# Spread weight refills, whole-quarter read-back, key operands by GpSimd, filler products, GpSimd sort and split, row maxima ahead of batch 1's latents

## What was changed

Layer 0: the weight refills of pairs 12 to 23 are issued two for every three pairs; the scatters take two turns throughout, so four arrays are left; tokens lie in the arrays in another order, so that a quarter is read back by one DMA with a longer run for each partition; the separate read of two arrays goes. Layer 1: three of group 0's operand loads (the keys') go out from GpSimd's queue; batch 1's latents, queries, keys and values are made between the first units; ScalarE keeps batch 1's queries and keys in fp32, and GpSimd splits them during steps 1 to 16, with the stores at step 20; the sort's chain of small operations moves from VectorE to GpSimd, the copies around it to ScalarE; affinities of batch 0 are computed before its units; the experts' variance is worked out from the first one's instead of from statistics. TensorE gets filler products (`keep_going`, results unused). Not shown below: renamed semaphores and banks, the index arithmetic for the new order of rows, an activation table load placed by hand as a dummy SiLU, the rest of the sort's chain on GpSimd (the same steps as before, a reduction taken in halves, about 35 operations), and smallW's three copies, now on GpSimd.

```diff
-    THIRD = 18
-
-    def turn_of(p):
-
-        return p % 3 if p < THIRD else p % 2
-
-    def turns_before(p, i):
-
-        return sum(1 for q in range(p) if turn_of(q) == i)
...
-        NACC, LATE = 6, 4
+        NACC = 4
...
-        acc_t = acc_rows.rearrange("(a t p) d -> p a t d", p=P, a=NACC)
+        acc_t = acc_rows.rearrange("(a p t) d -> p a t d", p=P, a=NACC)
...
-            eng.wait_ge(s_stk[g % 3], 16 * 7 * (g // 3 + 1))
+            if g == 0:
+                eng.wait_ge(sm["s_stkq"], 48)
+            eng.wait_ge(s_stk[g % 3], 16 * (7 * (g // 3 + 1) - (0 if g % 3 else 3)))
...
-                sp.wait_ge(sm["s_h"], p - RING + 1)
+                sp.wait_ge(sm["s_h"], 3 * (p - RING) // 2 + 1)
                 sp.dma_start(w1r[:, p - RING, :, :], w1_v[:, 8 * p:8 * p + 8, :]).then_inc(s_w1[p - RING], 16)
-
-            sp.wait_ge(s_sc[2], 16 * turns_before(NP, 2))
-            for j in range(2):
-                sp.dma_start(accs2[:, j, :, :], acc_t[:, LATE + j, :, :]).then_inc(sm["s_acc2"], 16)
             for i in range(2):
-                sp.wait_ge(s_sc[i], 16 * turns_before(NP, i))
+                sp.wait_ge(s_sc[i], 16 * (NP // 2))
             sp.wait_ge(sm["s_h"], NP)
             for c in range(4):
                 b, t4 = chunk(c)
-                for j in range(LATE):
-                    sp.dma_start(accs[:, b, j, t4, :], acc_t[:, j, 4 * c:4 * c + 4, :]).then_inc(s_x[c], 16)
+                sp.dma_start(accs[:, b, :, t4, :], acc_t[:, :, 4 * c:4 * c + 4, :]).then_inc(s_x[c], 16)
...
-                    for side in range(2):
+                    for side in range(2 if g else 1):
...
-            store_parts(1)
...
+                if n == 20:
+                    store_parts(1)
...
-                i = turn_of(p)
-                if turns_before(p, i):
-                    pool.wait_ge(s_sc[i], 16 * turns_before(p, i))
+                if p >= 2:
+                    pool.wait_ge(s_sc[p % 2], 16 * (p // 2))
                 pool.indirect_dma_start(out=acc_rows,
                                         out_offset=bass.IndirectOffsetOnAxis(ap=s_idx[:, p:p + 1], axis=0),
                                         in_=xg[:, p, :], in_offset=None,
-                                        compute_op=ALU.add).then_inc(s_sc[i], 16)
+                                        compute_op=ALU.add).then_inc(s_sc[p % 2], 16)
...
+            pool.wait_ge(sm["s_x1"], 4)
+            pool.wait_ge(sm["s_scr"], 16 * 6)
+            for x in range(3):
+                rows = slice(3 * DH * x, 3 * DH * x + 3 * DH)
+                pool.dma_start(stack(1, 0)[rows, :, :].rearrange("p j t -> p (j t)"),
+                               k_scr[0, :, 0].rearrange("y d n -> d y n")).then_inc(sm["s_stkq"], 16)
+            def split_late(i, stage):
+                side, c = SPLITS[1][i]
+                cols, n = split_cols(c), nth_split(1, side, c)
+                hi, mid, low = [parts[1][side][:, st, cols] for st in range(3)]
+                rest = late_qk[:, side, cols]
+                if stage == 0:
+                    if i == 0:
+                        pool.wait_ge(sm["s_scr"], 16 * 6)
+                    pool.wait_ge(sm["s_qk"], i + 1)
+                    pool.tensor_copy(hi, rest).then_inc(sm["s_hi"], 1)
+                if stage == 1:
+                    pool.wait_ge(sm["s_hi"], n)
+                    pool.tensor_tensor(rest, rest, hi, ALU.subtract).then_inc(sm["s_rest"], 1)
+                if stage == 2:
+                    pool.wait_ge(sm["s_rest"], n)
+                    pool.tensor_copy(mid, rest).then_inc(sm["s_mid"], 1)
+                if stage == 3:
+                    pool.wait_ge(sm["s_mid"], n)
+                    pool.tensor_tensor(low, rest, mid, ALU.subtract).then_inc(sm["s_lo"], 1)
...
+            def sort_tokens():
+                pool.wait_ge(sm["s_rkc"], 1)
+                for k in range(4):
+                    if k:
+                        pool.wait_ge(sm["s_rs"], 2 * k)
+                    src = cum[:, (k - 1) % 2, :, :] if k else rank[:, 1, :, :]
+                    sh, dst = 1 << k, cum[:, k % 2, :, :]
+                    pool.tensor_copy(dst[:, 0:sh, :], src[:, 0:sh, :]).then_inc(sm["s_rs"], 1)
+                    pool.tensor_tensor(dst[:, sh:NT, :], src[:, sh:NT, :], src[:, 0:NT - sh, :], ALU.add).then_inc(sm["s_rs"], 1)
...
+                pool.wait_ge(sm["s_rs"], 29)
+                pool.tensor_copy(pos[:, :], pos_f[:, :]).then_inc(sm["s_te"], 1)
...
+            sort_tokens()
...
+                if 1 <= n <= 16:
+                    split_late((n - 1) // 4, (n - 1) % 4)
...
+            def keep_going(bank, n):
+
+                for _ in range(n):
+                    nc.tensor.matmul(bank, identb[:, :], causal_row[:, 0:512], start=True, stop=True)
...
-            def sum_early(c):
-
+            def sum_up(c):
+                b, t4 = chunk(c)
                 if c == 3:
                     pe.wait_ge(sm["s_bte"], 3)
-                if c == 0:
-                    pe.wait_ge(sm["s_acc2"], 32)
-                for j in range(2):
-                    nc.tensor.matmul(sum_bank(c), ident[:, :], accs2[:, j, 4 * c:4 * c + 4, :].rearrange("p t d -> p (t d)"),
-                                     start=(j == 0), stop=False)
-
-            def sum_late(c):
-                b, t4 = chunk(c)
-                pe.wait_ge(s_x[c], 16 + 16 * LATE)
-                for j in range(LATE):
+                pe.wait_ge(s_x[c], 32)
+                for j in range(NACC):
                     last = nc.tensor.matmul(sum_bank(c), ident[:, :], accs[:, b, j, t4, :].rearrange("p t d -> p (t d)"),
-                                            start=False, stop=(j == LATE - 1))
+                                            start=(j == 0), stop=(j == NACC - 1))
                 last.then_inc(sm["s_sum"], 1)
 
+            keep_going(pS[:, 1, 0:512], 8)
             for c in range(NC):
-                sum_early(c)
-            for c in range(NC):
-                sum_late(c)
+                sum_up(c)
+                keep_going(pS[:, 1, 0:512], (6, 4, 4, 4)[c])
...
+            for t in range(0, BT, 2):
+                affinities(t)
             turn_tokens(1)
-            make_latents(1)
-            make_q(2)
-            make_q(3)
...
                 if u == 1:
+                    make_latents(1)
+                if u == 2:
+                    make_q(2)
+                    make_q(3)
+                if u == 3:
                     make_k(2)
+                if u == 4:
                     make_k(3)
+                if u == 5:
                     make_v(1)
-                if 0 <= u - AFF0 < NT // 2:
-                    affinities(2 * (u - AFF0))
-                if u == AFF0 + 9:
+                if 6 <= u < 6 + BT // 2:
+                    affinities(BT + 2 * (u - 6))
+                if u == AFF0 + 10:
                     count_earlier()
             turn_m(0)
+            pe.wait_ge(sm["s_v1e"], NC)
             for u in range(NU, units_before(0)):
+                keep_going(pM[:, :], 3)
                 unit(u)
+            keep_going(pM[:, :], 2)
...
-            def sum_counts(k):
-
-                if k:
-                    dve.wait_ge(sm["s_rt"], 5 + 2 * k)
-                else:
-                    dve.wait_ge(sm["s_rkc"], 1)
-                src = cum[:, (k - 1) % 2, :, :] if k else rank[:, 1, :, :]
-                sh, dst = 1 << k, cum[:, k % 2, :, :]
-                nc.vector.tensor_copy(dst[:, 0:sh, :], src[:, 0:sh, :]).then_inc(sm["s_rt"], 1)
-                nc.vector.tensor_tensor(dst[:, sh:NT, :], src[:, sh:NT, :], src[:, 0:NT - sh, :], ALU.add).then_inc(sm["s_rt"], 1)
...
-            def experts_stats(b):
-
-                for t in range(b * BT, b * BT + BT):
-                    dve.wait_ge(sm["s_xn"], NT + t + 1)
-                    nc.vector.bn_stats(stats[:, t, :], xn[:, t, :]).then_inc(sm["s_st"], 1)
-                ln_var(2, range(b * BT, b * BT + BT), 0 if b == B - 1 else None)
-
-            def take_rest(b, side, c):
-
-                n = nth_split(b, side, c)
-                side_, cols = split_cols(side, c)
-                dve.wait_ge(sm["s_hi"], n)
-                nc.vector.scalar_tensor_tensor(qk_mem[:, side_, cols], (q_bank, k_bank)[side](c), bcol1[:, side:side + 1],
-                                               parts[side][:, 0, cols], ALU.add, ALU.subtract).then_inc(sm["s_rest"], 1)
-
-            def take_low(b, side, c):
-
-                n = nth_split(b, side, c)
-                side_, cols = split_cols(side, c)
-                dve.wait_ge(sm["s_mid"], n)
-                nc.vector.tensor_tensor(parts[side][:, 2, cols], qk_mem[:, side_, cols], parts[side][:, 1, cols],
+            def experts_stats():
+
+                dve.wait_ge(sm["s_rstd"], 20)
+                nc.vector.tensor_tensor(newt[:, :], mv[:, :, 1], rstd[:, :], ALU.mult).then_inc(sm["s_lnb"], 1)
+                dve.wait_ge(sm["s_lnb"], 1)
```

(150 more changed lines are left out.)

142 lines of the change are left out of this document (59 added, 83 removed).

## The computation

```python
def _L0_ffn_ref(x, Wr, W1, b1, W2, b2):
    vals, idx = jax.lax.top_k(logits.T, cap)          # 48 experts x 64 tokens
    ...
    out = jnp.zeros_like(xf).at[idx.reshape(-1)].add(y.reshape(-1, D))
def _L1_attn_ref(x, Wq, bq, Wkd, bkd, Wku, bku, Wo, bo):
    q = (x @ Wq + bq).reshape(B, T, H, D)
    kv_latent = jax.nn.gelu(x @ Wkd + bkd, approximate=False)
    lat = kv_latent[..., :L] + kv_latent[..., L:]
    kv = lat @ Wku + bku
    ...
    attn = jnp.where(causal, attn, -jnp.inf)
    attn = jax.nn.softmax(attn, axis=-1)
def _L1_ffn_ref(input_features, centroids, ln_g, ln_b, w1, b1, w2, b2):
    eid = jnp.argmax(x @ centroids.T, axis=-1)
    ...
    # tokens of expert e: relu(layernorm(x) @ w1[e] + b1[e]) @ w2[e] + b2[e]
```

## Where the time went without the edit

| What | Value |
|---|---|
| median of 3 executions | 579.61 us (578.99 to 581.58) |
| profiled execution, its own time | 581.79 us |
| its span in the trace | 580.1 us |
| busy PE (TensorE) | 503.1 us, 87% of the span |
| busy DVE (VectorE) | 400.2 us, 69% |
| busy ACT (ScalarE) | 316.5 us, 55% |
| busy POOL (GpSimd) | 146.5 us, 25% |
| mean granted TensorE clock | 0.921 of full speed |

### Profiler output for the unedited kernel

The page is one execution under the profiler, slowest core; times in us unless marked ns, Lnnn a source line. Parts: engine busy times, 40 slices in busy tenths (PEclk is TensorE's granted clock), DMA queues, the critical chain, the costliest instruction groups (busy, mean ns, idle before and its releaser), DMA issues. The chain is left out here.

```text
span 580.1 us, 10112 instructions
## 1 busy us (share of the span) xinstructions
PE 503.1 (87%) x3366; PEld 266.9 (46%) x3366; DVE 400.2 (69%) x1162; ACT 316.5 (55%) x641; POOL 146.5 (25%) x175
## 2 busy tenths in 40 slices
PE   3979989899948867867999999999999999999882
PEld 2647777665523333612335445455454454554321
DVE  7589553266700884998788888888888888874135
ACT  2445556556501663432576766666666566666673
POOL 3000036556850000102642021020120210211772
PEclk9999999999958967555899999999999999999996
DMA  4999996397379149820113012021030120000112
GB/s 128 247 138 235 275 287 161 92 279 159 37 173 253 37 154 277 268 94 16 35 49 94 11 41 75 17 80 38 14 103 10 27 89 15 15 10 9 28 47 72
DMA packets 106024, 60.76 MB, mean 105 GB/s; under 512 B 30378, under 2 KB 100292, under 8 KB 104772
## 3 DMA queue, kind: packets, MB, share of 16 engines
q1 hardware_dynamic: 100724, 54.86, 37.4%
q0 software_dynamic: 5248, 5.25, 5.1%
HBM read 42.68 MB, written 17.39 MB: 104 GB/s over the span
## 5 line engine op out<-in xcount | busy, mean ns | idle before, releaser
L1742 ACT ACTIVATE qk_mem<-pT 128x512 f32<-128x512 f32 (+3 forms) x320 | 146.1, 493 | 108.5 <-PE pT L936 105.4
L1421 DVE CUSTOM_DVE_ANT_0 pS<-pS,causal_row 128x640 f32<-128x640 f32 (+7 forms) x256 | 188.8, 779 | 21.9 <-PE pS L914 20.5
L914 PE MATMUL pS<-w1r 72*128 72x512 bf16 (+3 forms) x384 | 102.8, 359 | 9.8 <-DVE negm L1421 6.4
L936 PE MATMUL pT<-w1r 75*128 75x512 bf16 (+3 forms) x320 | 103.6, 337 | 4.9 <-ACT qk_mem L1742 2.0
L586 POOL TENSOR_SCALAR_AFFINE_SELECT qk_mem<-qk_mem 128x512 f32<-128x512 f32 x64 | 42.7, 667 | 213.0 <-ACT qk_mem L1742 187.8
L951 PE MATMUL pM<-qk_mem,xnT 128*32 128x512 f32 (+3 forms) x768 | 82.7, 502 | 7.4 <-DVE w2s L1497 4.1
L936 PEld LDWEIGHTS pT<-w1r 75*128 75x128 bf16 x320 | 32.6, 102 | 54.0 <-ACT qk_mem L1742 36.8
L914 PEld LDWEIGHTS pS<-w1r 72*128 72x128 bf16 x384 | 36.3, 105 | 40.0 <-DVE negm L1421 20.3
L534 POOL DMA_INDIRECT mem<-xn_rows,g_idx x24 | 23.1, 962 | 83.1 <-DVE s_idx L1279 72.3
L548 POOL DMA_INDIRECT acc_rows<-mem,s_idx x24 | 37.1, 1547 | 23.6 <-DMA acc_rows<-mem,s_idx 9.9
L1421 DVE DVE_READ_ACCUMULATOR2_ANT negm<- 128x1 f32 x256 | 35.8, 140 | 0.0
(11 more groups left out here) (292 smaller groups left out, 758.7 us busy)
## 6 DMA issues: line engine op xcount, KB each, us to landing
w1r<-in_L_ffn_W_dram SPq DMA_DIRECT2D x24, 512.0 KB, 6.8
acc_rows<-mem SPq DMA_DIRECT2D x6, 1024.0 KB, 10.2
w1r<-q_scr SPq DMA_DIRECT2D x24, 192.0 KB
w1r<-k_scr SPq DMA_DIRECT2D x24, 192.0 KB
w1r<-acc_rows SPq DMA_DIRECT2D x16, 256.0 KB, 5.0
w2s<-in_L_ffn_W_dram SPq DMA_DIRECT2D x4, 768.0 KB, 12.8
mem<-in_L_ffn_w_dram SPq DMA_DIRECT2D x1, 2048.0 KB, 12.0
mem<-in_L_ffn_w_dram SPq DMA_DIRECT2D x8, 256.0 KB, 6.5
```

What stands on the lines that cost most here:

```text
L914: last = nc.tensor.matmul(pS[:, u % 2, at:at + w], stack(0, g)[0:KQ, h, qt * P:qt * P + P], stack(1, g)[0:KQ, h, k0:k0 + w], start=True, s ...
L936: nc.tensor.matmul(bank, stack(1, g)[0:KM, j, kt * P:kt * P + P], stack(0, g)[0:KM, j, q0:q0 + cols], start=True, stop=True).then_inc(sm[" ...
L1421: last = nc.vector.tensor_tensor_reduce(row, row, causal_row[:, S - keys:S], 1.0, -3.0e38, ALU.add, ALU.max, negm[:, j + h, qt:qt + 1])
L1742: nc.scalar.activation(pr1[:, n % 2, j, 0:cols], pT[:, j % 2, 0:cols], ACT.Exp, scale=SC1).then_inc(sm["s_e1"], 1)
```

## Measured

Change in run time: +2.1%.

| What | Before | Changed |
|---|---|---|
| median, same chip | 580.6 us (578.99 to 589.95, 4 runs) | 592.38 us (589.48 to 595.54, 4 runs) |
| ratio of the changed kernel to before | | 1.0214 (95% interval 1.0141 to 1.0286) |
| profiled execution, span | 581.79 us, 580.1 us | 592.87 us, 591.1 us |
| mean granted clock, profiled | 0.921 | 0.915 |

The change makes the kernel slower, where 569 us was forecast. On another chip the same kernel stood at 1.0147 (1.0067 to 1.0228) of the kernel before.

What follows compares the result with a forecast made beforehand. Serial stretches between 160 and 270 us, before attention, were taken to bound the kernel, with VectorE the limit up to the split maxima. Terms -4 - 2 - 7 + 2 = -11 us gave 569 us, range 561 to 578 us.

Steps and rivals of the forecast that it cites:

- end of layer 0's scatters: Layer 0, scatters trailing to 171.30 us: without the early read of two accumulator arrays and with refills spread, they end 6 us earlier.
- read-back and sums, with the fillers between them: Layer 0's quarter sums on TensorE: one DMA per quarter gives back perhaps 1 us, filler products between quarters cost 3 us.
- last SiLU of the sums to the first unit (second DMA queue): First unit waits for stacked operands until 223.80 us; two queues issuing them instead of one save 2 us.
- first unit to the split maxima: To 262.92 us, VectorE-limited: it loses 13 us of work, but TensorE may become the limit, so 7 us is counted.
- first steps of the attention: GpSimd has token scatters, selections and batch 1's splits in one queue; selections hold up the weighted sums, costing 2 us.
- The forecast's way to the other side: GpSimd's sort ends after the first scores, delaying the first selection 10 us; splits slow 16 steps: about 583 us; slower 0.09.

## Afterwards

### Why the prediction was wrong

The forecast was a gain of 11 us; the trace shows a loss of 11.0 us. Stage by stage (us, plus is longer):

| Step | forecast | trace |
|---|---|---|
| end of layer 0's scatters | -6 | +3.1 |
| read-back and sums, with the fillers between them | +2 | +1.8 |
| last SiLU of the sums to the first unit (second DMA queue) | -2 | +0.8 |
| first unit to the split maxima | -7 | -3.2 |
| split maxima to the first score | no term | +3.6 |
| first steps of the attention | +2 | +4.8 |

**The step that failed, and the main cause as far as the runs show it: two turns of scatters instead of three.** Each of the 24 adding scatters waits for the earlier one of its turn. The forecast gave the loss of the third turn no term, and looked for the gain in the early read that goes. Scatters that should have ended 6 us earlier ended 3.1 us later, 9.1 us of the 22 us between forecast and trace. The first and the 12th scatter (start us, us, engine, line, operation; idle before), in the kernel before and then in the changed one:

```profile
119.62 1.62 POOL L548 DMA_INDIRECT acc_rows<-mem,s_idx  x1 [7.53 <-DVE mem L1320]
...
144.52 1.54 POOL L548 DMA_INDIRECT acc_rows<-mem,s_idx  x1 [0.30 <-issue]
```

```profile
119.11 1.65 POOL L543 DMA_INDIRECT acc_rows<-mem,s_idx  x1 [8.61 <-DVE mem L1342]
...
141.83 1.56 POOL L543 DMA_INDIRECT acc_rows<-mem,s_idx  x1 [2.91 <-DMA acc_rows<-mem,s_idx]
143.69 1.56 POOL L543 DMA_INDIRECT acc_rows<-mem,s_idx  x1 [0.31 <-issue]
148.21 1.56 POOL L543 DMA_INDIRECT acc_rows<-mem,s_idx  x1 [2.96 <-DMA acc_rows<-mem,s_idx]
150.07 1.56 POOL L543 DMA_INDIRECT acc_rows<-mem,s_idx  x1 [0.30 <-issue]
```

In the changed kernel two go out, then a pause until one has landed. From 116 to 150 us these waits are 11.9 us, and 3.8 us in the kernel before, whose third turn bridges them. It is the stretch in which the weight refills load the DMA engines (busy share 0.84 from 120 to 145 us, 0.39 from 150 to 158 us). From the first to the 12th scatter the three traces with three turns take 24.5 to 25.0 us, the eight with two turns 30.5 to 32.1 us: with and without fillers, with the refills spread or at once (30.5 us). Behind the 12th the missing early read makes up 2.5 us, although two turns still hold the pace at one scatter every 2.02 us, against 1.85 us in the kernel before while nothing held it up. Issuing the refills at once moved the last scatter by 0.3 us, so spreading them neither helped nor hurt; the waits of 11.9 us fell to 6.2 us there while the 12th scatter started only 0.6 us earlier, so the starts say more than the waits.

In the times, two turns put into the kernel before, with the last two arrays empty but still read early, made it 1.0113 (1.0024 to 1.0201) of its time, 6.6 us. In the other direction, with the fillers out of both, three turns brought the changed kernel from 1.0118 (1.0051 to 1.0184) to 0.9993 (0.9948 to 1.0038) of the kernel before, 7 us; the medians of all runs, 590.69 us of six and 586.80 us of twelve, differ by 3.9 us. Beside them, taking only the fillers out moved the median by 1.9 us. How much of the loss the turns make is still not settled: the delay in the trace is 3.1 us, and at a like clock the kernel with three turns was not the faster one (585.71 us at 0.908 with two; 587.31 to 592.57 us at 0.909 with three).

The Trainium skill, "DMA: Bandwidth & Descriptors", section "Anatomy of one DMA — SWDGE (gpsimd) path", says that a DMA's fixed cost lies mostly in its completion, which can be long where the target is HBM. These scatters add into HBM, and the trace has 3.2 us at the least and 3.4 us as the median from issue to landing; it does not show how that divides.

**The fillers: half seen.** Fillers are products whose results nobody uses, put into TensorE's queue to keep its clock up. The forecast counted 3 us for those between the sums, and that was right: ScalarE's four SiLUs take 13.3 us from first to last, and 10.3 us without fillers. It left out the 17 around the last units before the first score. There the wait for the first score is serial for TensorE, because the score stands behind all extra units in its queue:

```profile
265.76 1.49 PE L943 MATMUL pM<-causal_row,identb 128*128 128x512 bf16 x3
267.04 0.74 PE L1004 MATMUL pS<-w1r 72*128 72x512 bf16 x2
267.57 1.49 PE L943 MATMUL pM<-causal_row,identb 128*128 128x512 bf16 x3
268.86 0.85 PE L1004 MATMUL pS<-w1r 72*128 72x512 bf16 x2
```

At half clock three fillers cost 1.5 us, twice the unit that follows; last split to first score grew from 5.0 to 8.6 us, and is 4.6 us without fillers. Nevertheless the fillers are the smaller part of the loss: added alone to the kernel before they made 1.0038 (0.9982 to 1.0095; medians of all runs 589.57 and 586.45 us), and taken from the changed kernel they moved it from 1.0147 to 1.0118, with intervals that overlap (medians 592.62 and 590.69 us). What they cost in the queue, the clock mostly gives back: the kernel before had mean clocks of 0.911 to 0.936 with them and 0.902 to 0.927 without.

**The clock: not in the forecast as a term.** In the profiled execution the steps lost 4.8 us up to the third copy. Windows of 4 us (from:to, length, busy time of PE, PEld, DVE, ACT and POOL, granted clock, DMA share, GB/s), first the kernel before, then the changed one, then a second trace of the same changed kernel:

```profile
284.00:288.00 4.00, 3.52 (x28) 1.59 (x25) 3.18 (x9) 3.31 (x7) 3.20 (x5) 1.00 0.11 37
292.00:296.00 4.00, 3.96 (x25) 0.98 (x24) 3.14 (x7) 2.96 (x6) 3.08 (x4) 1.00 0.15 50
```

```profile
276.00:280.00 4.00, 2.84 (x13) 0.95 (x12) 3.53 (x10) 2.01 (x4) 1.79 (x3) 0.83 0.00 0
284.00:288.00 4.00, 3.25 (x16) 0.68 (x15) 3.10 (x8) 1.11 (x3) 1.74 (x3) 0.50 0.06 18
292.00:296.00 4.00, 4.00 (x20) 1.68 (x19) 2.67 (x7) 2.98 (x6) 3.35 (x5) 0.50 0.10 33
```

```profile
284.00:288.00 4.00, 2.88 (x28) 1.17 (x26) 3.68 (x13) 1.60 (x6) 2.20 (x4) 1.00 0.10 35
292.00:296.00 4.00, 3.96 (x31) 1.69 (x32) 2.24 (x6) 2.66 (x5) 3.46 (x4) 1.00 0.10 33
```

The fillers bring 2.4 GHz at 272 us; TensorE then has gaps (2.84 of 4 us busy from 276 us; from 274 to 280 us it waits 1.3 us for VectorE's maxima and 0.5 us for ScalarE), and the clock is back at 1.2 GHz until 299 us. In the second trace it is up from 284 us, and the stage takes 55.4 instead of 58.7 us. So 3.3 us of the 4.8 differ between two executions of one kernel. The Trainium skill, "TensorE: Matmul & The Clock Gate", Part 1, says that the clock follows how busy TensorE has been recently, and that the ramp to the higher clock varies between runs of one kernel. The traces agree as far as they go: the clock fell while TensorE had those gaps, and it was up again at 284 us in one execution and at 299 us in the other. The Trainium skill, in the same Part 1, puts that ramp at under 1% of a typical kernel; here the clock falls back in five stretches, and executions of the changed kernel lie 8 us (1.4%) apart with their clocks, which is more.

**The maxima stage: right mechanism, half the size.** VectorE lost the splits' subtractions (rests and lows) and the sort, as the forecast said, and the stage from the first unit to the split maxima went from 39.1 us to between 35.8 and 36.5 us in every variant of the changed kernel, a gain of about 3 us, not 7. The stall of 2.6 us did not go: latents, queries and keys between the units make new ones (VectorE waits 2.64 us at 234.68 us, 1.54 us at 236.83 us).

**The second queue: no gain.** The forecast had 2 us for issuing the keys' operand loads from GpSimd's queue. Last SiLU to first unit is 27.7 us against 26.9 us, 26.2 us without fillers. The keys' loads, issued by GpSimd from 216.52 us beside the experts' weights from 218.51 us, took up to 11.6 us to land, and the first unit waited for them.

**GpSimd's queue: right size, cause not shown.** About 2 us were forecast for the first steps, because GpSimd then has token scatters, selections and splits in one queue. From the first to the third copy the changed kernel takes 36.7 us instead of 34.9 where the clock is full. Which of GpSimd's tasks costs it, if one does, was not settled: with the splits at steps 7 to 22 it is 36.6 us. The forecast's way to the other side, that the sort would end too late, did not occur: the positions are ready at 265.5 us, with the maxima.

What stays open is the clock's part. The traces of three and two turns differ by 3.5 us (2.5 in the scatters, 1.0 in the sums), the medians by 3.9 us, the ratios by 7 us. Five of the twelve runs with three turns and no fillers had mean clocks of 0.927 or more, none of the ten with two turns and no fillers was above 0.921. Whether three turns bring the higher clock, or it was chance, was not tested.

### What to carry to other kernels

The depth of a chain of dependent DMAs must be judged in the stretch where the DMA engines are loaded, not by its pace in a quiet one: a third turn that idles at the end can be what keeps the start moving. Fillers that raise TensorE's clock belong where its queue waits anyway; ahead of a step on the critical path they cost their time at the low clock. And when executions differ by more than a change is worth, cut both traces into stages and compare stage by stage.

### What was not expected of the hardware

Loads put on a second queue brought no earlier start: three of 192 KB from GpSimd's queue took 6.4 to 11.6 us while one of 2048 KB and 8 of 256 KB followed on SyncE's. The read-back in 4 DMAs of 1 MB instead of 16 of 256 KB left read-back and sums at 22.0 us without fillers, against 22.2 us before. The granted clock of a stretch reached 2.4 GHz 15 us apart in two traces of one kernel (284 and 299 us).
